# Two transformer blocks with self- and cross-attention: first loads, constants and scratch zeros in another order

## The edit

The order of the first loads, and who makes the constants:

```diff
+ZEROED = [("q1", 0), ("q1", 1), ("q2", 0), ("q2", 1), ("q1", 2), ("q2", 2)]
+FIRST_STAGED = min(z for z, slot in enumerate(PLAN) if any(part >= 0 for _, part in slot.staged)) + 1
...
-        CONSTS = 8
+        CONSTS = 7
...
@@ SyncE: stage_group
-                if part < 0 and q.n == 0:
-                    sp.wait_ge(scratch_zero, 16 * 2 * N)
+                if part < 0 and q.g == 0:
+                    first = splits_for(q, part)[0][:2] == ZEROED[0]
+                    sp.wait_ge(first_scratch_zero if first else scratch_zero, 16 if first else 16 * (len(ZEROED) - 1))
+                if part >= 0 and (q.n == 0 or q.n == 2):
+                    sp.wait_ge(key_ones, 1 + (q.n > 0))
...
@@ SyncE: ahead of the plan
-            for h in range(HALVES):
+            def load_tokens(h):
                 sp.dma_start(X[:, HT * h:HT * h + HT, :], x[TQ * h:TQ * h + TQ, :].rearrange("(t p) d -> p t d", p=P)
                              ).then_inc(x_in[h], 16)
-            for l in range(L):
-                sp.dma_start(gcol[:, l, :, :, :], w["gains"][l]).then_inc(small_in, 16)
-                sp.dma_start(b1col[:, l, :, :], w["ff_b1"][l]).then_inc(small_in, 16)
+
+            def load_small(l):
+                sp.dma_start(gcol[:, l, :, :, :], w["gains"][l]).then_inc(small_in[l], 16)
+                sp.dma_start(b1col[:, l, :, :], w["ff_b1"][l]).then_inc(small_in[l], 16)
+
+            def load_first(k):
+                n = ("q1", "k1", "v1").index(k)
+                sp.dma_start(w3[:, n, :, :], w["qkv1"][0].rearrange("p s k d -> p s (k d)")[:, n, :].rearrange(
+                    "p (k d) -> p k d", k=KC)).then_inc(first_in[k], 16)
+
+            def load_context(n):
+
+                k0, k1 = TC_CHUNKS[n]
+                if k1 == JT:
+                    sp.dma_start(CT[0:J - k0 * P, k0, :], ctx_in[k0 * P:J, :]).then_inc(ctx_loaded[n], 16)
+                    load_weights("kv2", 0)
+                    return
+                sp.dma_start(CT[:, k0:k1, :], ctx_in[k0 * P:k1 * P, :].rearrange("(t p) c -> p t c", p=P)).then_inc(ctx_loaded[n], 16)
+
+            load_tokens(0)
+            load_small(0)
+            load_first("k1")
+            load_tokens(1)
+            load_first("q1")
+            load_first("v1")
             load_bias(0, 0)
-            load_weights("qkv1", 0)
-            full = (JT - 1) * P
-            sp.dma_start(CT[:, 0:JT - 1, :], ctx_in[0:full, :].rearrange("(t p) c -> p t c", p=P)).then_inc(ctx_loaded, 16)
-            sp.dma_start(CT[0:J - full, JT - 1, :], ctx_in[full:J, :]).then_inc(ctx_loaded, 16)
-
-            sp.wait_ge(consts, CONSTS)
-            columns = KS.shape[2]
-            for e in range(2):
-                sp.dma_start(KS[ROWS * e + DATA:ROWS * e + ROWS, :, :].bitcast(F32),
-                             V["C"][0:ROWS - DATA, 0:columns].rearrange("r (o n) -> r o n", o=1).to_broadcast([ROWS - DATA, 2, columns])
-                             ).then_inc(key_ones, 16)
+            load_small(1)
             sp.wait_ge(queries_zero, 2)
-            zeros = QS[0:SCORE - DATA, 0, 0, 0, :].bitcast(F32).rearrange("r (o n) -> r o n", o=1)
-            for s in ("q1", "q2"):
-                for i in range(N):
-                    sp.dma_start(scr[s, i][:, DATA:SCORE, :].rearrange("h r n -> r h n"),
-                                 zeros.to_broadcast([SCORE - DATA, H, TQ])).then_inc(scratch_zero, 16)
-            load_weights("kv2", 0)
...
                 for q, part in slot.staged:
                     stage_group(q, part)
+                if 0 <= z - FIRST_STAGED < len(TC_CHUNKS):
+                    load_context(z - FIRST_STAGED)
...
@@ GpSimd
-            gp.memset(V["C"][:, :], 1.0).then_inc(consts, 1)
+            gp.memset(KS[:, :, 2 * JP:].bitcast(F32), 1.0).then_inc(key_ones, 1)
...
-                if t < HT - 1:
-                    return
-
+                if t == HT - 1 and (stage, i) == ("n1", 1):
+                    add_bias("n1", 0)
+                if t == HT - 1 and (stage, i) != ("n1", 0):
+                    add_bias(stage, i)
...
+                if place[:3] == ("n1", 1, HT - 1):
+                    gp.memset(KS[:, :, 0:2 * JP].bitcast(F32), 1.0).then_inc(key_ones, 1)
+                    gp.memset(V["C"][:, :], 1.0).then_inc(value_ones, 1)
...
@@ ScalarE
-            act.wait_ge(small_in, 16 * 2 * L)
+            act.wait_ge(rows_zero, 1)
+            zeros = OU[0:(SCORE - DATA) * H, 0, :]
+            for s, i in ZEROED:
+                nc.scalar.dma_start(scr[s, i][:, DATA:SCORE, :], zeros).then_inc(
+                                        first_scratch_zero if (s, i) == ZEROED[0] else scratch_zero, 16)
+            act.wait_ge(consts, CONSTS)
+            activation(tried[:, :], minus_half[:, :], ACT.Identity).then_inc(warm, 1)
+            act.wait_ge(small_in[0], 16 * 2)
...
@@ VectorE
+            v.memset(OU[0:64, 0, :], 0.0).then_inc(rows_zero, 1)
...
@@ TensorE
-                if weights:
-                    pe.wait_ge(w_in[weights], 16 * (l + 1))
+                if weights == "qkv1" and l == 0:
+                    pe.wait_ge(first_in[s], 16)
+                elif weights:
+                    pe.wait_ge(w_in[weights], 16 * (l + (weights != "qkv1")))
...
-                    pe.wait_ge(ctx_loaded, 32)
+                    pe.wait_ge(ctx_loaded[f % len(TC_CHUNKS)], 16)
...
-                if no == 0:
-                    pe.wait_ge(key_ones, 32)
+                if u == 0 and n in (0, 2):
+                    pe.wait_ge(key_ones, 1 + (n > 0))
```

More of the change, by code:

```diff
@@ L550, in blocks_kernel @@
         minus_half = sb("minus_half", [P, 1])
+        tried = sb("tried", [P, 1])
         eye = sb("eye", [P, P])
@@ L573, in blocks_kernel @@
         queries_zero = sem("queries_zero")
+        rows_zero = sem("rows_zero")
+        first_scratch_zero = sem("first_scratch_zero")
         scratch_zero = sem("scratch_zero")
         key_ones = sem("key_ones")
+        value_ones = sem("value_ones")
+        warm = sem("warm")
         x_in = [sem(f"x_in{h}") for h in range(HALVES)]
-        small_in = sem("small_in")
+        small_in = [sem(f"small_in{l}") for l in range(L)]
+        first_in = {k: sem("first_in_" + k) for k in ("k1", "q1", "v1")}
         bias_in = [sem(f"bias_in{n}") for n in range(3)]
         w_in = {k: sem("w_in_" + k) for k in WEIGHTS}
-        ctx_loaded = sem("ctx_loaded")
+        ctx_loaded = [sem(f"ctx_loaded{n}") for n in range(len(TC_CHUNKS))]
         raw_in = [sem(f"raw_in{i}") for i in range(2)]
@@ L839, in _ @@
+            load_tokens(0)
[4 more added lines that the diff above has]
+            load_first("v1")
+            load_bias(0, 0)
+            load_small(1)
+            sp.wait_ge(queries_zero, 2)
             last = []
-            for slot in PLAN:
+            for z, slot in enumerate(PLAN):
                 if slot.step == LATER:
@@ L886, in root_and_bias, with add_bias @@
                 gp.tensor_tensor(rstd[:, 1, t:t + 1], rstd[:, 0, t:t + 1], minus_half[:, :], ALU.pow).then_inc(rstd_done, 1)
-                if t < HT - 1:
-                    return
+                if t == HT - 1 and (stage, i) == ("n1", 1):
+                    add_bias("n1", 0)
+                if t == HT - 1 and (stage, i) != ("n1", 0):
+                    add_bias(stage, i)
+            def add_bias(stage, i):
+                no, l = LN0[stage, i], layer(stage, i)
                 pool.wait_ge(bias_in[int(stage[1]) - 1], 16 * (l + 1))
@@ L959, in beside @@
                 free, l = bank_free[BANK[no]], layer(s, i)
+                if place[:3] == ("t1", 2, 0):
+                    act.wait_ge(small_in[1], 16 * 2)
                 act.wait_ge(fill_ready, no + 1)
@@ L988, in beside @@
                     else:
-                        act.wait_ge(key_ones, 32)
+                        act.wait_ge(value_ones, 1)
                     heads = h1 - h0
@@ L1024, in take_sums @@
                 act.wait_ge(weighed, q.end)
+                if q.n == 0:
+                    act.wait_ge(first_scratch_zero, 16)
+                    act.wait_ge(scratch_zero, 16 * (len(ZEROED) - 1))
                 if q.n >= SUM_RING:
```

## The program it belongs to

```python
def block(x, context, ...):                      # run twice, with each layer's own weights
    h1 = _ln(x, n1_g, n1_b)
    x = _attn(h1, h1, q1, k1, v1, o1_w, o1_b, heads) + x        # 20 heads of 16
    h2 = _ln(x, n2_g, n2_b)
    x = _attn(h2, context, q2, k2, v2, o2_w, o2_b, heads) + x
    h3 = _ln(x, n3_g, n3_b)
    proj = h3 @ ff_w1 + ff_b1
    a, g = jnp.split(proj, 2, axis=-1)
    return a * jax.nn.gelu(g, approximate=False) @ ff_w2 + ff_b2 + x
# x (4, 512, 320), context (4, 1601, 192), all float32; _attn: softmax(q k^T / 4) v, then @ wo + bo
```

## Baseline

| what | value |
|---|---|
| device time, median of 3 runs | 826.14 us (823.55 to 827.48) |
| the profiled execution | 825.57 us |
| its span on the slowest core, and over the cores | 823.8 us, 818.1 to 823.8 |
| TensorE busy (matmuls) | 723.5 us, 88% |
| VectorE, ScalarE, GpSimd busy | 480.7, 381.3, 129.1 us |
| TensorE busy by slice of 20.6 us, slices 1 to 8, tenths | 3 5 6 9 6 9 9 9 |
| granted TensorE clock, the same slices, tenths | 9 8 7 9 8 9 9 9 |
| bytes moved, slices 1 to 5 | 197, 141, 185, 220, 159 GB/s |
| issue of the context's last transfer on SyncE's queue (L824) | 5.29 us, from 5.10 us on |

### Profiler output for the unedited kernel

How to read it: one execution, slowest core, us unless ns; L and a number is a source line. 1 busy time by engine, 2 the same in 40 slices (tenths; PEclk the granted TensorE clock), 3 DMA queues, 4 the chain that set the end, 5 groups by cost and what they waited for, 6 DMA issues and landing times.

```text
span 823.8 us, 13943 instructions; the slowest of 8 cores (818.1 to 823.8 us)
## 1 busy us (share of the span) xinstructions
PE 723.5 (88%) x4956; PEld 480.7 (58%) x4956; DVE 480.7 (58%) x1030; ACT 381.3 (46%) x750; POOL 129.1 (16%) x194
## 2 busy tenths in 40 slices
PE   3569699969999999999899996897998899999597
PEld 3346356636655566557576565774565566565385
DVE  4057487457787888885664233225834898882411
ACT  2106355701567676665845742121662046668320
POOL 6001011201222222141112202010111000000200
PEclk9879899988999999999999996999999589999789
DMA  8567543362558675548573137655552212212070
GB/s 197 141 185 220 159 149 83 76 193 66 154 144 217 166 190 164 154 126 250 166 219 96 44 118 222 207 160 145 146 113 72 76 32 77 63 43 88 1 232 24
DMA packets 85113, 110.74 MB, mean 134 GB/s; under 512 B 11677, under 2 KB 73790, under 8 KB 84470
## 3 DMA queue, kind: packets, MB, share of 16 engines
q1 hardware_dynamic: 83126, 109.59, 48.4%
q0 software_dynamic: 1920, 0.26, 0.2%
HBM read 69.12 MB, written 35.81 MB: 127 GB/s over the span
## 4 chain that ended last, share of the span: by engine, by line
PE 68%; DVE 11%; DMA 8%; SPq 7%; issue 3%; ACT 1%; POOL 1%; DVEq 0%; POOLq 0%; ACTq 0%
PE pr L1301 18%; PE po L1320 15%; PE pd L1287 9%; DVE mxC L1137 4%; DMA room<-parts 4%; DMA QS<-scr_q 3%; PE pd L1256 3%; PE pd L1267 3%; PE pd L1208 3%; PE pf L1287 3%; DVE mxS L1137 2%; PE pf L1227 2%; SPq L836 2%; PE pf L1235 2%; PE pd L1235 2%
## 5 line engine op out<-in xcount | busy, mean ns | idle before, releaser
L1021 ACT ACTIVATE ET<-pr 128x512 f32<-128x512 f32 (+1 forms) x510 | 276.9, 596 | 159.5 <-PE pr L1301 154.5
L1137 DVE TENSOR_REDUCE mxC<-pd 128x1 f32<-128x400 f32 (+1 forms) x368 | 192.1, 564 | 51.8 <-PE pd L1287 51.2
L1301 PEld LDWEIGHTS pr<-QS,KS 128*128 128x128 f32 (+1 forms) x1020 | 137.0, 187 | 103.9 <-ACT ET L1021 64.6
L1287 PE MATMUL pd<-KS,QS 128*128 128x400 f32 (+2 forms) x466 | 151.5, 402 | 49.2 <-DMA QS<-scr_q 26.8
L1301 PE MATMUL pr<-QS,KS 128*128 128x256 f32 (+1 forms) x1020 | 190.2, 309 | 0.2 <-DMA QS<-MT 0.2
L1320 PE MATMUL po<-ET,V 128*32 128x256 f32 (+1 forms) x2040 | 163.6, 394 | 0.1
L1287 PEld LDWEIGHTS pd<-KS,QS 128*128 128x128 f32 x466 | 87.4, 202 | 68.3 <-issue 34.3
L1137 DVE TENSOR_REDUCE mxS<-pd 128x1 f32<-128x512 f32 x98 | 62.8, 677 | 32.7 <-PE pd L1287 32.4
L915 POOL DMA_DIRECT2D QS<-MT x60 | 33.5, 559 | 290.8 <-DVE MT L1155 290.8
L1320 PEld LDWEIGHTS po<-ET,V 128*32 128x32 f32 (+1 forms) x2040 | 39.9, 107 | 63.6 <-ACT ET L1021 29.4
L1137 DVE TENSOR_REDUCE mxC<-pf 128x1 f32<-128x400 f32 (+1 forms) x112 | 63.1, 564 | 13.2 <-PE pf L1287 13.2
(11 more groups left out here) (115 smaller groups left out, 745.4 us busy)
## 6 DMA issues: line engine op xcount, KB each, us to landing
room<-parts SPq DMA_DIRECT2D x60, 320.0 KB, 4.4
KS<-scr_k SPq DMA_DIRECT2D x90, 150.0 KB, 3.3
parts<-room SPq DMA_DIRECT2D x40, 256.0 KB, 2.4
raw<-ff_w_dram SPq DMA_DIRECT2D x40, 192.0 KB, 3.4
QS<-scr_q SPq DMA_DIRECT2D x60, 100.0 KB
scr_k<-split SPq DMA_DIRECT2D x12, 400.0 KB
scr_q<-split SPq DMA_DIRECT2D x36, 128.0 KB
KS<-scr_k SPq DMA_DIRECT2D x30, 150.8 KB, 3.0
```

What stands on the lines that cost most here:

```text
L1021: activation(ET[0:q.rows[k], s % 2, e, :], pr[job % PR][0:q.rows[k], :], ACT.Exp).then_inc(score_free, 1)
L1137: v.reduce_max(mx[q.kind][:, t, h, c:c + 1], banks[UNIT_BANK[no]][:, 0:last - first], AX_X).then_inc(unit_free, 1)
L1287: mm(banks[UNIT_BANK[no]][:, 0:last - first], queries[:, t * P:(t + 1) * P], keys, start=True, stop=True).then_inc(unit_ready, 1)
L1301: ins = mm(pr[job % PR][0:m, p * TQ:(p + 1) * TQ], keys, queries, start=True, stop=True)
```

## Measured

The edit saved 1.7% of the run time.

The changed kernel takes 812.99 us (median of 4 runs, 811.38 to 814.26), the kernel before 826.81 us (4 runs, 823.55 to 829.24) beside it: a ratio of 0.9834, 95% interval 0.9813 to 0.9856, so 13.8 us faster. Forecast were 814.5 us and a range of 807.5 to 820.5. The profiled execution took 811.38 us; its cores' spans are 801.7 to 809.6 us, against 818.1 to 823.8 us before.

What follows compares the result with a forecast made beforehand. The first score matmul, held up by the queries' rows, was taken to set the kernel's time. Gains of 12.4 and 1.5 us less 2.5 for the context: net 11.4, 826.1 to 814.7 us; predicted 814.5, range 807.5 to 820.5.

Steps and rivals of the forecast that it cites:

- the first score matmul: TensorE idled 15.11 us before it, waiting for the first queries' rows; an earlier start should reach the end almost whole.
- six broadcast transfers of zeros: On SyncE's queue from 13.57 to 29.39 us, 15.82 us; the split ready at 22.76 us was stored only at 35.62.
- a way around: The change takes the zeros' issue off SyncE's queue; ScalarE's queue sends plain rows before it has other work.
- The sum: First unit: split 22.76, three stores 2.04, landing 4.24, wake-up 0.3, queries' load 4.30: 33.6 us for 46.04, gain 12.4.
- earlier constants: Before the first statistics, a half-size memset replaces the 3.80 us one, and ScalarE's table load comes early: about 1.5 us gained.
- the context in the way: Context, 1.23 MB and 5.29 us of issue, goes out among the first groups' stores and loads: 2.5 us taken back.
- The load of the queries: Last term before the first unit, taken as 4.30 us from the profile of the kernel before.
- The rival: Delayed context and weights pile up before a later queries' load, stall grows 5.3 plus 6.6 us; kernel ends at 827 us.
- the later load of 13.52 us: A queries' load landing at 75.69 us in the kernel before, read as a sign that queues there are already crowded.
- the late memsets on GpSimd: Part of the case for the other side: the late 5 us of memsets hold the first maxima.

## Afterwards

### Why the total was right and the reason wrong

**The main cause.** Two transfers filled the constant rows of the keys with ones, 528.5 KB each, both from the same 16 partitions, each to 16 others. They needed 15.5 us to land, kept the DMA engines busy at a low rate (110 GB/s from 20 to 25 us), and the zeros, weights and biases behind them were slow to issue, so that the first stores of keys and queries went out late. A memset in their place, with nothing else of the change but GpSimd's order of constants and of the first addition of a bias, took the kernel from 824.4 to 813.4 us (ratio 0.9873, so about 10.5 of the 13.8 us); sending them again in the changed kernel brought 817.2 us (0.9903) against 0.9834 for the whole change. Nobody waited for the ones themselves: their last packet ended at 29.0 us, and the first unit began at 46.04 us. The rate as the table by stretches of the kernel before shows it (busy us by engine, clock, DMA share, GB/s):

```profile
10.00:15.00 5.00, 1.83 (x8) 1.46 (x9) 3.50 (x7) 2.76 (x4) 4.31 (x8) 1.00 0.90 264
...
20.00:25.00 5.00, 5.00 (x22) 3.85 (x21) 0.85 (x2) 1.19 (x3) 0.00 (x0) 1.00 0.82 110
25.00:30.00 5.00, 5.00 (x22) 3.84 (x21) 0.00 (x0) 1.28 (x3) 0.00 (x0) 1.00 0.20 52
```

and of the kernel after, without them:

```profile
20.00:25.00 5.00, 5.00 (x20) 3.55 (x20) 0.43 (x1) 1.24 (x3) 5.00 (x2) 1.00 0.77 228
```

At about the same busy share, 110 GB/s with the ones and 228 without. The Trainium skill, "SBUF — State Buffer", section on the DMA port swizzle, lists 104 GB/s for a transfer of 1 MiB that touches partitions 0 to 15, four of the sixteen ports, which is where the ones were read. The 110 GB/s of this trace, in which other transfers have a share, are near that figure; no run here changed the partitions, so that the ports are the cause of the rate is not shown.

Full engines are not the whole of it. The issues of the kernel before, one by one (start, duration; L836 zeros, L695 weights, L698 biases):

```profile
15.22 4.16 SPq L836
...
27.38 2.00 SPq L836
...
29.43 1.77 SPq L695
...
31.24 1.83 SPq L698
```

The longest fall where the engines are full, but from 25 to 30 us the share is 0.20 and an issue still takes 2.00 us. The weights and biases took about as long to issue without the ones (1.74 and 1.58 us). Why issues are slow there is not shown.

**Where the kernel is bound.** The prediction said that the first score matmul sets the start of all behind it, and that its lead reaches the end. This held: the first score matmul (the first unit) came 13.0 us earlier (47.7 to 34.7 us, mean of the cores), the first group's maxima 13.0 us, the last group's 13.3 us, and the time fell by 13.8 us.

**Why the queries' rows were late.** Here the prediction failed. It said that the store of the queries was late because six broadcast transfers of zeros spent 15.82 us of SyncE's queue. It named the ones too among what leaves the queue, but gave them no part in the delay, and put 12.4 us on the store that then follows its split at once. With the zeros alone moved to ScalarE's queue the kernel still took 820.8 us, 0.995 of before: the jam passed on to the next issues (biases 4.45 us, three stores 6.85 us), and the queries' load went out only 5.1 us earlier. With the old zeros put back in the changed kernel nothing was lost (812.8 us), and they took 7.20 us to issue. The trace had the duration of the zeros' issue, and the prediction read this duration as their own cost. That the total came out right is luck to this extent: the same change also took away the ones. Behind that reading stood another: that ScalarE's queue would be a way around. The Trainium skill, "DMA: Bandwidth & Descriptors", section on queues, rings and completion order, says that SyncE's and ScalarE's queues each have a ring on the same 16 DMA engines; by that rule another queue does not escape full engines. No run here sent anything on ScalarE's queue while the ones moved, so this is not shown; with the ones gone, rows of zeros on SyncE's queue gave 812.1 us, the same as on ScalarE's.

**The sum.** Its other end was right: without the jam the store follows the split at once. The forecast of the first unit was 33.6 us (end of the split, three stores, their landing, the load), less 1.5 for earlier constants, plus 2.5 for the context in the way: 34.6 us; measured were 34.7 us (mean of the cores). The 33.6 us added the issue of three stores whole to their landing, which overlap: the same sum for the kernel before gives 46.5 us in place of 46.04. The load of the queries was put at 4.30 us and took 7.52, because two parts of the context go out 1 us ahead of it: for this loss, 3.5 us from load to unit in the mean, 2.5 us were allowed. Putting the context ahead of the plan gave 4.8 us again and the first unit at 32.3 us. The earlier start by constants and table load was put at 1.5 us; the first matmuls for keys (the k1 matmuls) began 2.1 us earlier. These errors partly cancel. That 11.4 us were forecast and 13.8 measured comes mostly from the start of the sum: the 46.04 us of the kernel before were those of one core, and the mean of the eight was 47.7.

**The other side.** The rival saw the context pile up in front of the later load of 13.52 us. It did not: that load took 13.68 us and TensorE's idle time ahead of the units behind it went from 7.45 to 8.02 us. Nor did the late memsets on GpSimd, 5.45 and 3.80 us, hold the maxima: they ended at 27 us, and the first maxima came at 44.6 us.

**How the parts add.** The zeros alone gave 4 us, the ones alone 10.5 us, the whole change 13.8 us. With the context early the two add up: from the kernel before with the ones by memset alone to the changed kernel with the context put ahead of the plan, the first unit moved from 36.3 to 32.3 us and the time from 813.4 to 808.5 us. What differs between these two is the zeros' move, the order of the first loads and ScalarE's earlier table load; no run parts them. With the context late the zeros are worth nothing, as the queue is free in time either way (first key store at 17.7 us with the old zeros, 18.3 us without). Against the context ahead of the plan, the late context let the queries' load go out 1.1 us earlier and cost it 3.5 us to the first unit. What stays open is why the two transfers of ones ran at this rate, why issues behind the zeros are slow with the engines nearly idle, and what of the 10.5 us is due to the other order of constants and bias that came with the memset (1.7 us at the k1 matmuls).

### What to carry to other kernels

A DMA issue that takes several times its usual duration (here 4.45 us for what took 0.43 us on an empty queue) can be a symptom: look for what was issued just before it, landed late, and moved few GB/s while the DMA engines were full. Taking out the slow issues themselves handed most of the wait to the next ones: 4 us were gained of 15.82 us of issue. Constants for a few partitions were better written here by a memset than sent, though it wrote all 128 partitions, ahead of the loads that fill the rest; and a bulk load that has room at the start should not go out just ahead of a small transfer that the first matmul waits for.

### What the runs showed of the hardware

- Two copies of 528.5 KB each within on-chip memory, from 16 partitions to 16 others each, issued in 1.4 to 3.1 us, landed 15.5 to 16.9 us after their issue, with DMA engines over 0.8 busy at 110 to 116 GB/s; the loads and stores before them, or in their place, moved 228 to 298 GB/s at a share of 0.77 to 0.95. In the packet records of the kernel before (slowest core) the 64 packets of the ones, 16.9 KB each, ran from 15.6 to 29.0 us with a median of 1.95 us; those of the context, 11.5 KB each, had a median of 0.53 us.
- The duration of an issue on SyncE's queue follows what is ahead of it: six broadcasts of 40 KB took 15.82 us behind the context and the ones, 6.25 us behind the context alone and 7.20 us behind the first loads.
- A small load (the first queries, transfers of 100 KB) took 4.30 to 4.40 us on the chain, and 7.52 us with two parts of 384 KB of the context issued 1 us ahead of it.
